# Loading compact expert results from GpSimd's queue instead of SyncE's

## The edit

The waits and the two DMA issues of `load_c` leave SyncE's program and stand at the head of `put_c` in GpSimd's, with the same addresses, buffers and semaphores.

```diff
-            def load_c(m):
-
-                sp_.wait_ge(s_cst, 32 * (m + SLIP + 1))
-                if m == 0:
-                    sp_.wait_ge(s_pev, TC)
-                if m >= 4:
-                    sp_.wait_ge(s_ysc[m % 4], 16 * CH * (m // 4))
-                sp_.dma_start(yc[m % 4], yc_d[BLK * m:BLK * (m + 1), :].rearrange("(p c) q -> p c q", c=CH)).then_inc(s_yc[m % 4], 16)
-                sp_.dma_start(dc[m % 4][:], dc_d[BLK * m:BLK * (m + 1), :].rearrange("(p c) q -> p (c q)", c=CH)).then_inc(s_yc[m % 4], 16)
-
...
-                if n >= NBK + SLIP + 4:
-                    load_c(n - NBK - SLIP - 4)
...
                 store_c(n)
-                if n == last - 3:
-                    load_c(n - 1 - NBK - SLIP)
-                if n < last:
-                    load_c(n - NBK - SLIP)
...
             def put_c(m):
 
+                pool.wait_ge(s_cst, 32 * (m + SLIP + 1))
+                if m == 0:
+                    pool.wait_ge(s_pev, TC)
+                if m >= 4:
+                    pool.wait_ge(s_ysc[m % 4], 16 * CH * (m // 4))
+                L.dma_start(yc[m % 4], yc_d[BLK * m:BLK * (m + 1), :].rearrange("(p c) q -> p c q", c=CH)).then_inc(s_yc[m % 4], 16)
+                L.dma_start(dc[m % 4][:], dc_d[BLK * m:BLK * (m + 1), :].rearrange("(p c) q -> p (c q)", c=CH)).then_inc(s_yc[m % 4], 16)
                 pool.wait_ge(s_yc[m % 4], 32 * (m // 4 + 1))
                 for c in range(CH):
                     L.indirect_dma_start(ys_d[1][:, :], bass.IndirectOffsetOnAxis(ap=dc[m % 4][:, c:c + 1], axis=0),
```

## The computation

```python
x_flat = x.reshape(-1, Cx)
router_probs = jax.nn.softmax(x_flat @ router_w.T, axis=-1)
expert_weights, expert_indices = jax.lax.top_k(router_probs, K)          # K = 2
expert_weights = expert_weights / (jnp.sum(expert_weights, axis=-1, keepdims=True) + 1e-09)
out = jnp.zeros_like(x_flat)
for e in range(E):                                                       # E = 8
    w_e = jnp.sum(jnp.where(expert_indices == e, expert_weights, 0.0), axis=-1)
    h = jax.nn.relu(x_flat @ w1[e].T + b1[e])
    out = out + w_e[:, None] * (h @ w2[e].T + b2[e])
...
x = _layernorm(x + _L1_ffn_ref(x, ...), axis=-1)
```

## The kernel as it stood

| | us |
|---|---|
| median of 3 runs | 649.37 |
| the profiled execution's own time | 654.42 |
| its span in the profile | 652.7 |
| TensorE busy | 509.4 (78%) |
| VectorE busy | 417.5 (64%) |
| GpSimd busy | 296.8 (45%) |
| the 32 indirect DMAs of `put_c` (L1896), busy | 31.4, 982 ns each |
| idle of GpSimd ahead of them | 25.4, of it 17.2 on the load of `y_where` |

### One profiled run, no edit

The page is one execution under the profiler, slowest core; times in us unless marked ns, Lnnn a source line. Parts: engine busy times, 40 slices in busy tenths (PEclk is TensorE's granted clock), DMA queues, the critical chain, the costliest instruction groups (busy, mean ns, idle before and its releaser), DMA issues.

```text
span 652.7 us, 9115 instructions
## 1 busy us (share of the span) xinstructions
PE 509.4 (78%) x2615; PEld 407.5 (62%) x2615; DVE 417.5 (64%) x1183; ACT 370.5 (57%) x736; POOL 296.8 (45%) x366
## 2 busy tenths in 40 slices
PE   4775779898989898988567598899998988978300
PEld 2654567777777777877445476677886766766200
DVE  4829788888878787387432258867675667654214
ACT  4244646656666564345130455888887777976204
POOL 0223644353635443244776103877203784125745
PEclk9566988979888989669686799999999998989755
DMA  7033516060506050040111444588776898897532
GB/s 244 24 117 105 186 34 212 10 212 9 195 10 210 11 192 28 4 146 1 41 42 54 156 149 141 196 258 293 255 257 226 223 259 232 213 233 218 161 122 104
DMA packets 37632, 94.41 MB, mean 145 GB/s; under 512 B 9984, under 2 KB 10464, under 8 KB 36208
## 3 DMA queue, kind: packets, MB, share of 16 engines
q1 hardware_dynamic: 33488, 85.31, 41.8%
q0 software_dynamic: 4096, 8.53, 4.2%
HBM read 67.93 MB, written 32.95 MB: 155 GB/s over the span
## 4 chain that ended last, share of the span: by engine, by line
PE 47%; DVE 14%; POOL 13%; issue 8%; ACT 8%; DMA 8%; SPq 1%; DVEq 0%; ACTq 0%; POOLq 0%
PE ps L982 5%; PE ps L422 5%; PE ps L424 4%; PE ps L423 4%; DMA stage<-w_split 3%; PE ps L920 3%; PE ps L888 3%; POOL xs L1908 3%; POOL x_sorted L1889 2%; ACT x L637 2%; PE ps L1120 2%; PE ps L909 2%; POOL y_back L1896 2%; PE ps L1117 2%; DVE acc L1443 2%
## 5 line engine op out<-in xcount | busy, mean ns | idle before, releaser
L1889 POOL DMA_INDIRECT x_sorted<-x,pos x64 | 63.6, 993 | 21.4 <-issue 18.5
L1693 DVE TENSOR_TENSOR x_lo<-acc,x_hi 128x512 fp32r<-128x512 f32 x60 | 41.1, 687 | 45.3 <-ACT x_hi L1350 45.3
L422 PE MATMUL ps<-wst,stage 128*128 128x512 f32 x120 | 51.8, 432 | 13.6 <-DMA stage<-w_split 13.6
L1443 DVE SCALAR_TENSOR_TENSOR acc<-raw,convw_sb,acc 128x512 f32<-128x512 f32 x72 | 58.1, 809 | 6.5 <-ACT raw L1216 5.2
L637 ACT ACTIVATE x<-x,shiftln,rstdln 128x128 f32<-128x128 f32 x80 | 32.9, 488 | 36.7 <-POOL shiftln L631 36.7
L424 PE MATMUL ps<-wst,stage 128*128 128x512 f32 x120 | 48.6, 405 | 0.0
L423 PE MATMUL ps<-wst,stage 128*128 128x512 f32 x120 | 48.6, 405 | 0.0
L982 PE MATMUL ps<-Wu_sb,h 128*128 128x128 f32 x256 | 44.3, 326 | 2.7 <-DVE h L1557 2.7
L1346 ACT ACTIVATE acc<-ps,bsel 128x512 f32<-128x512 f32 x60 | 42.2, 703 | 6.9 <-PE ps L424 6.9
L982 PEld LDWEIGHTS ps<-Wu_sb,h 128*128 128x128 f32 x256 | 39.0, 231 | 7.0 <-DVE h L1557 3.5
L1896 POOL DMA_INDIRECT y_back<-xT_sb,dc x32 | 31.4, 982 | 25.4 <-DMA dc<-y_where 17.2
(11 more groups left out here) (282 smaller groups left out, 1548.4 us busy)
## 6 DMA issues: line engine op xcount, KB each, us to landing
stage<-w_split SPq DMA_DIRECT2D x60, 512.0 KB, 5.0
w_split<-wst SPq DMA_DIRECT2D x8, 1024.0 KB, 10.3
xg<-x_sorted SPq DMA_DIRECT2D x30, 264.0 KB, 4.2
x_sorted<-in_pad SPq DMA_DIRECT2D x6, 1056.0 KB, 8.5
rows<-decay_rows SPq DMA_DIRECT2D x8, 512.0 KB, 5.4
y_compact<-z SPq DMA_DIRECT2D x11, 256.0 KB
y_back<-z SPq DMA_DIRECT2D x9, 256.0 KB, 2.3
wraw<-in_w1T SPq DMA_DIRECT2D x8, 256.0 KB, 9.2
```

The source lines that it names most:

```text
L422: pe.matmul(dst, a_hi, b_hi, start=start, stop=False)
L1443: s_tap.inc(V.scalar_tensor_tensor(out=a, in0=raw[:, i, k:k + TILE], scalar=convw_sb[:, i, k:k + 1], in1=a, op0=ALU.mult, op1=ALU.add))
L1693: V.tensor_tensor(h1_lo[i], h1[i], h1_hi[i].bitcast(F32), ALU.subtract).then_inc(s_hlo, 1)
L1889: L.indirect_dma_start(xs_d[b][:, :], bass.IndirectOffsetOnAxis(ap=pos[b][:, k, c:c + 1], axis=0), x3[b][:, c, :], None).then_inc(s_scat, 16)
```

## Forecast, written ahead of the run

GpSimd's in-order scatters were taken to bound the end; loads ahead of each unit's 5.1 us make 8.5 to 9.8 us, so scatters end some 17 us later: 666 us, range 657 to 674.

## Timing with the edit

The edit cost 3.4% of the run time.

The changed kernel takes 671.56 us (median of 6 runs, 668.24 to 676.01) where the kernel before, beside it on the same chip, takes 649.94 us: a ratio of 1.0342, 95% interval 1.0306 to 1.0379. It is slower by 21.6 us by these medians. The ratio is of fast executions alone: it fits 649.37 us for the kernel before, its median without one of 655.79 us, which lies 1.7% above its fastest. The profiled executions took 674.36 us after (span 672.2) and 654.42 us before (span 652.7).

A forecast was written before the change was run, and what follows sets the result against it.

The forecast's parts named there:

- its sum: Scatters of eight units: seven periods of 9.15 us and a last 5.1 us end at about 646, some 17 us later.
- the end is set by GpSimd's scatters: From the fifth unit on: scatters stand back to back, 5.1 us a unit; final loads start once the last has landed.
- SyncE's relief brings nothing: SyncE's queue: two issues of some 0.44 us a unit go, a weight load perhaps about 1 us earlier; GpSimd is later.
- The term for a unit from the first scatter to that of the next: GpSimd's queue: issue and landing, 3.5 to 4.8 us, ahead of each 5.1 us of scatters, so 8.5 to 9.8 us.
- An issue was taken at 1.26 us: Head of each unit on GpSimd: the first load's issue takes as long as an indirect DMA, 1.26 us.
- A landing was put at 2.2 to 3.5 us from its issue: Head of each unit on GpSimd: the second load lands 2.2 to 3.5 us after its issue.
- the first unit starts at about 577 us: First unit: GpSimd, free at 572.0, scatters from about 577, as before at 577.26, so little is gained.
- What follows the last scatter stays as it is: Final part behind GpSimd's last scatter: its time does not change.
- The way to no loss: GpSimd issues and lands both loads within about 1.8 us; eight 6.9 us units from 577, about 650 us; within 1%: 0.05.

## Review

### Why the prediction was right, and where its terms were off

The kernel was forecast to be slower, 666 us within 657 to 674; 671.56 us were measured, 21.6 us above the kernel before. The way was right, and 21.6 us lie at the upper end of the 12.5 to 22 us that its sum allowed.

The main cause is the overlap that was lost on GpSimd. GpSimd works in order, and before the change SyncE loaded the next units while GpSimd sent the scatters of this one (the four indirect DMAs of a unit), so that the last four units stood 5.06 us apart. With its own loads at the head of each unit, GpSimd issues two (0.57 us each), waits some 2.1 to 2.3 us until they have landed, and only then scatters: 8.1 to 8.24 us for each of the last four. From the first scatter to the last the trace is 16.6 us longer, 8.0 of it issues on GpSimd and 8.7 more waiting, of which 8.3 stand in the last four units. Two runs show that it is the lost overlap and not GpSimd's queue. With the loads left in GpSimd's queue but issued one unit ahead, a unit took 6.30 us and the kernel 654.13 us against 647.21 us before it on the same chip, so that a loss of 3.42% became 0.84% (3.3% and 1.1% by the medians). Some two thirds to three quarters went, which is not exactly the share of the overlap: issuing one unit ahead also removed most of the 11.9 us that the kernel before itself waits between its first and its last scatter, and it still pays for its issues. With the loads left in SyncE's queue but those of the last three units held back until the unit before had been sent, units stood 8.25 and 8.21 us apart, as with GpSimd's queue, and the kernel took 656.58 us against the same 647.21 us. For the first four units no run separates the queue from the overlap.

- The step that the end is set by GpSimd's scatters, and that SyncE's relief brings nothing, held. The weight load that stood behind the first unit's loads in SyncE's program was issued about 1 us earlier (574.14 against 575.27 us) and the last store 5.9 us earlier, but the final part starts when the last scatter has landed, and that came 17.9 us later.
- The term for a unit from the first scatter to that of the next, 8.5 to 9.8 us with 9.15 as the middle, came out on average at 9.04 us (first scatters at 578.55 and 641.83 us, seven steps), but by luck: two errors offset each other. An issue was taken at 1.26 us, as an indirect one, and a plain one cost 0.57; so the last four steps of the seven took only 8.1 to 8.24 us, below the lower bound. A landing was put at 2.2 to 3.5 us from its issue, read from a line that counts scatters with the loads; the eight loads of `y_where` alone had taken 2.4 to 4.6 us before, 3.7 at the median. In the changed kernel they took 2.4 to 2.6 in the last four units and up to 5.7 earlier: in the first unit, ahead of the seven steps, and in the third GpSimd waited 5.1 and 5.4 us behind the issue, in the fourth 3.9, so that two steps took 12.05 and 9.89 us. Stores were under way then, for the first and third unit weight loads too, and VectorE was at work; which of them delays a landing was not tried.
- The step that the first unit starts at about 577 us, as before, was mis-sized by some 1.5 us: its load was issued 0.7 us earlier than before (572.89 against 573.63 us) but took 5.4 us to land, against 3.4, and the first scatter started at 578.55 us.
- The step that failed is "What follows the last scatter stays as it is". It took 1.6 us more in the changed kernel (26.49 against 24.90 us from the last scatter's start to the end of the span). Of this, 1.3 us lie behind ScalarE's last instruction, and 0.3 between the last scatter and SyncE's first load of the final part (2.75 against 2.42 us from start to start).
- The way to no loss, that two loads are issued and landed within 1.8 us, was summed wrongly: eight units of 6.9 us from 577 end at 632.2 us, not where they did before, at 628.8. It would have taken 1.4 us a unit; the last four units cost 3.1 to 3.2 us above 5.06.

By these terms the spans of the two profiled executions differ by 19.5 us, where some 17 were forecast. The medians differ by 21.6 us. Of the 2.1 us between, 1.7 come from the executions that were profiled, 4.5 us above its median before and 2.8 after, and 0.4 from time outside the span (2.2 us after, 1.7 before).

The Trainium skill's page "DMA: Bandwidth & Descriptors", section "Issuing engines are not separate DMA queues", says that DMAs started by the scalar, sync or gpsimd engine all run on the same 16 DMA engines and interleave there, and that starting them on several engines at once saves only the time that an engine takes to start them. The runs agree: a unit whose loads are not overlapped took 8.2 us whether GpSimd or SyncE issued them, and what differs is the time of an issue, 0.57 us on GpSimd against 0.39 and 0.44 at the median for the two on SyncE.

The Trainium skill's page "DMA: Bandwidth & Descriptors", section "Anatomy of one DMA — SWDGE (gpsimd) path", gives about 2.0 us plus the bytes over 436 GB/s for one transfer in GpSimd's path; for the 256 KB of a unit that is an estimate of 2.6 us. The trace of the changed kernel has 2.7 us at the least, a median of 2.9 and 4.7 at the most, so the estimate is close to the fastest of the eight.

What stays open: the 0.84% that the look-ahead kernel still loses were not taken apart by a run of their own. Its trace tells where to look, counted from where GpSimd is free for the first unit. The first scatter comes after 7.4 us, against 5.3 and 4.7 in the two traces of the kernel before, since GpSimd first waits 3.65 us for the second unit's store. What follows the last scatter's start takes 26.3 us against 24.9 and 25.0. The stretch between is no longer than before, 49.65 us against 50.54 and 48.65: the 1.24 us more for each unit that issues loads are made up for by waits that are gone. How much each is worth in the time was not tried.

### What to carry to other kernels

In this kernel a load was best left on an engine that has nothing to do with its result; on its consumer's queue one step ahead it came next, and at the head of the step that needs it, it was worst. Where an in-order engine issues a load and waits for it at once, issue and landing are added to each step (here 3.2 us on 5.06 in the late units). Before a transfer is moved to bring it nearer to what it waits for, look at whether the consumer waits for it at all: the last four of the eight units here waited 0.46 us in all, and the three steps between them carry 9.4 of the 16.6 us that the stretch of scatters grew by.

### What the runs showed of the hardware

- A plain load cost GpSimd 0.57 us of its own time, whether it moved 256 KB or 2 KB; an indirect one mostly took 0.96 to 1.01 us, and 0.30 us passed before the next. From a scatter to a plain load behind it no such gap is seen: the fourth scatter of the first unit ended at 583.57 us, where the next load's issue began (the timeline after, above).
- In the two kernels in which GpSimd issues plain loads the span ends 5.2 us behind ScalarE's last instruction (672.2 against 667.01, and 652.5 against 647.28), in the three in which SyncE issues them 3.9 us (652.7 against 648.79, 653.5 against 649.64, 652.1 against 648.18). The measured time is longer than the span by another 2.1 to 2.2 us in the former and by 1.7 to 1.8 in the latter. No run looked into the reason. ScalarE's last rows in the timelines of the changed kernel and of the kernel before:

```profile
665.36 1.65 ACT L621 ACTIVATE x<-x,shiftln,rstdln 128x128 f32<-128x128 f32 x4 [0.26 <-POOL shiftln L615]
```

```profile
647.14 1.65 ACT L637 ACTIVATE x<-x,shiftln,rstdln 128x128 f32<-128x128 f32 x4 [0.26 <-POOL shiftln L631]
```
